# State parts stored by step and turned per span; feed-forward products moved behind the candidate; layer sums formed in the recurrence

## What was changed

The two parts of the state are written by step, 8 values side by side (`h_steps`), where before they lay 40 tokens apart (`h16`). Once a span ScalarE copies each part into `h16` in the layout that the feed-forward reads (`turn_parts`, 320 columns).

In a step, `ffn_up` and `ffn_down` now stand between the candidate's products and those of the kept state. Before, one `ffn_up` stood ahead of the candidate's products, and two `ffn_up` or two to three `ffn_down` between the high and low products of the kept state. Up to three stand there now, in other steps. In the last window some still stand ahead of the candidate.

The kept rows of the sum are formed in the recurrence: VectorE adds x to the block's output and the state to x, span by span, four additions of 160 columns in steps 36 to 39. The choice is then one predicated copy into x. In `dense`, the first 480 tokens of sequence 0 are chosen and split before the block of the last 32 tokens is ready; the comparison of the scores comes ahead of the low parts of the last tokens' hidden tiles; those tiles have 6 buffers instead of 2; the load of the activation table is moved behind the last split. Nine idle products of 512 columns follow the last step.

```diff
@@ gru, tensor @@
+                        beside_z, later = ffn_products(span, jj)
                         if jj < len(ahead):
...
-                        first, middle, end = up_products(span, jj)
                         if span:
-                            for n in range(first, middle):
+                            for n in beside_z[0]:
                                 ffn_up(span, n)
+                            for n in beside_z[1]:
+                                ffn_down(span, n)
                         pe.wait_ge(s_rhhi, m)
                         recur(2, q, jj, reset, 0)
                         pe.wait_ge(s_rhlo, m)
                         recur(2, q, jj, reset, 1).then_inc(s_cp, 1)
+                        if span:
+                            for n in later[0]:
+                                ffn_up(span, n)
+                            if later[1] and span < FINAL:
+                                pe.wait_ge(s_tz, m)
+                            for n in later[1]:
+                                ffn_down(span, n)
...
                             recur(0, nq, njj, kept, 0)
-                        if span:
-                            for n in range(middle, end):
-                                ffn_up(span, n)
-                            if down_products(span, jj)[1]:
-                                pe.wait_ge(s_z, m)
-                            for n in range(*down_products(span, jj)):
-                                ffn_down(span, n)
-                        if m < S:
                             pe.wait_ge(s_klo, m)
                             recur(0, nq, njj, kept, 1)
+                        else:
+                            keep_busy(nc, bank[5], ones_bf, idle_rows[:], 9)
@@ gru, which products in which step @@
+        UP = count([(0, 3, 3, 3, 3, 0)[jj] if jj < TERMS else (3, 3, 2, 2, 2, 0)[jj % TERMS] if jj < 4 * TERMS else 0 for jj in range(SPAN)])
+        DOWN = count([3 if jj in (17, 23) or 24 <= jj < 34 else 2 if jj >= 34 else 0 for jj in range(SPAN)])
@@ gru, scalar and vector @@
+                def turn_parts(span, x):
...
+                    nc.scalar.activation(h16[:, x, :, 0:LENGTHS[span]].rearrange("p c t -> p t c"),
+                                         h_steps[:, x, span % 2, 0:LENGTHS[span]], ACT.Copy).then_inc(s_turn, 1)
...
+                def add_to_block(span, d):
+                    dve.wait_ge(s_blk, 2 * KD * span + d + 1)
+                    v = steps_of(blk, span)[:, d]
+                    nc.vector.tensor_tensor(v, v, steps_of(xT, span)[:, d], ALU.add).then_inc(s_bx, 1)
+                def add_state(span, d):
...
+                    v = steps_of(xT, span)[:, d]
+                    nc.vector.tensor_tensor(v, v, steps_of(hist, span)[:, d], ALU.add)
@@ dense, vector @@
-                def choose(b, d):
+                def choose(b, d, a=0, z=S):
                     dve.wait_ge(s_m, b + 1)
-                    nc.vector.copy_predicated(hist[:, d, b], mask, blk[:, d, b]).then_inc(s_sel, 1)
-
-                def layer0(b, d):
-                    x = xT[:, d, b, 0:S]
-                    dve.wait_ge(s_sel, b * KD + d + 1)
-                    nc.vector.tensor_tensor(x, x, hist[:, d, b], ALU.add).then_inc(s_y, 1)
+                    nc.vector.copy_predicated(xT[:, d, b, a:z], mask[:, a:z], blk[:, d, b, a:z]).then_inc(s_y, 1)
...
-                for f in range(3):
-                    tail_low(f)
+                nc.vector.tensor_tensor(xT[:, :, :, at:S], xT[:, :, :, at:S], hist[:, :, :, at:S], ALU.add).then_inc(s_bx, 1)
                 compare(0)
-                for f in range(3, KH):
+                for f in range(4):
                     tail_low(f)
                 masked(0)
-                dve.wait_ge(s_tblk, S // SPAN * 2 * KD)
-                for d in range(KD):
-                    choose(0, d)
-                    layer0(0, d)
+                for f in range(4, KH):
+                    tail_low(f)
+                    if f < 4 + KD:
+                        choose(0, f - 4, 0, at)
                 for d in range(KD):
                     low_x(0, d)
+                dve.wait_ge(s_tblk, S // SPAN * 2 * KD)
+                nc.vector.tensor_tensor(blk[:, :, :, at:S], blk[:, :, :, at:S], x_last, ALU.add).then_inc(s_bx, 1)
+                dve.wait_ge(s_bx, 2)
+                for d in range(KD):
+                    choose(0, d, at, S)
+                low_last()
```

More of the change, by code:

```diff
@@ L41 @@
 AHEAD = 2
+FULLS = 6
 EPS = float(np.finfo(np.float32).eps)
@@ L162, in program @@
             n_last = B * tail
-            last_q = LAST // SPAN % 2
-            last_under = (w16_1, w16_2, lambda x, k: h16[:, x, last_q, k * B:(k + 1) * B, 0:tail],
+            last_under = (w16_1, w16_2, lambda x, k: h16[:, x, k * B:(k + 1) * B, 0:tail],
                           [[hid16[:, x, u, 0:n_last] for u in range(KH)] for x in range(2)],
-                          [full16[:, u, 0:n_last] for u in range(2)], blk, fsc, silu_c, b1, b2)
+                          [full16[:, u, 0:n_last] for u in range(FULLS)], blk, x_last, fsc, silu_c, b1, b2)
             dense(nc, sem, A, bank, xT, hist, ident, ones, ones_bf, wr_rep, br,
@@ L280, in gru @@
         s_fup, s_gelu, s_fhi, s_flo, s_fdn, s_blk = ffn_sems
-        s_silu = sem("cond_silu")
+        s_silu, s_turn = sem("cond_silu"), sem("state_parts_turned")
+        s_bx = sem("inputs_added_to_block")
         names = (("W_r", "U_r", "C_r", "b_r"), ("W_z", "U_z", "C_z", "b_z"), ("W", "U", "C", "b"))
@@ L303, in place, with part_of @@
             return j // SPAN, j % SPAN
-        def h16_of(p, j):
+        def part_of(p, j):
             if j < 0:
-                return h16[:, p, 1, :, SPAN - 1]
-            return h16[:, p, j // SPAN % 2, :, j % SPAN]
+                return h_steps[:, p, 1, SPAN - 1]
+            return h_steps[:, p, j // SPAN % 2, j % SPAN]
         def columns(span):
@@ L329, in shared_piece @@
             return [v[:, i * CHUNK + a:i * CHUNK + z] for v in (raw, shared_parts[0], shared_parts[1])]
-        FFN_HIGH_AT = ((0, 27), (0, 28), (0, 33), (0, 34), (0, 39), (1, 0), (1, 1), (1, 2))
+        FFN_HIGH_AT = ((0, 27), (0, 28), (0, 33), (0, 34), (0, 39), (1, 2), (1, 3), (1, 4))
         FFN_LOW_AT = [(0, at) for at in range(28, 40)] + [(1, at) for at in (0, 0, 1, 1, 2, 2, 3, 3, 4, 5, 6, 9, 14, 15, 20, 21, 26, 27, 32, 33)]
-        SHARED_HIGH_AT = [(span, at) for span in range(3, 7) for at in (0, 4)]
@@ L334, in gru @@
-        SHARED_LOW_AT = [(span, at) for span in range(3, 7) for at in (1, 2, 3, 4, 5, 6, 9, 14)]
+        SHARED_HIGH_AT = [(span, SPAN - 1) for span in range(3, 11)]
+        SHARED_LOW_AT = [(span, at) for span in range(4, 12) for at in range(LOWS)]
+        TURN_AT = (0, 1)
         GELU_AT = (9, 10, 15, 16, 21, 22, 27, 28)
         SPLIT_AT = ((10, 11), (12, 13), (16, 17), (18, 19), (22, 23), (24, 25), (28, 29), (30, 31))
-        BLOCK_AT, CLEAR_AT, CLEAR_FINAL_AT = (1, 2), (33, 34), 5
-        GELU_FINAL_AT = (3, 4, 6, 8, 12, 13, 18, 19)
@@ L339, in gru @@
[L339 to L357, removed]
+        BLOCK_AT, CLEAR_AT = (2, 3), (33, 34)
+        GELU_FINAL_AT = (5, 6, 9, 10, 13, 14, 17, 18)
+        SPLIT_FINAL_AT = ((6, 7), (8, 9), (10, 11), (12, 13), (14, 15), (16, 17), (18, 19), (20, 21))
@@ new lines, in gru, with count @@
+        BLOCK_FINAL_AT, CLEAR_FINAL_AT, BLOCK_LAST_AT = (2, 3), (4, 7), (26, 27)
+        ADD_BLOCK_AT, ADD_STATE_AT = (36, 37), (38, 39)
+        ADD_BLOCK_FINAL_AT, ADD_STATE_FINAL_AT = (22, 23), (24, 25)
+        ADD_BLOCK_LAST_AT, ADD_STATE_LAST_AT, KEEP_LAST_AT = (28, 29), (30, 31), 20
+        def count(steps):
+            at = [0]
+            for n in steps:
+                at.append(at[-1] + n)
+            return at
+        UP_TERMS = [(k, w, 0) for k in range(KD) for w in range(2)] + [(k, 0, 1) for k in range(KD)]
@@ new lines, in gru @@
+        TAIL = LENGTHS[FINAL]
+        NONE = [0] * (SPAN + 1)
+        UP = count([(0, 3, 3, 3, 3, 0)[jj] if jj < TERMS else (3, 3, 2, 2, 2, 0)[jj % TERMS] if jj < 4 * TERMS else 0 for jj in range(SPAN)])
+        DOWN = count([3 if jj in (17, 23) or 24 <= jj < 34 else 2 if jj >= 34 else 0 for jj in range(SPAN)])
+        UP_FINAL_BESIDE_Z = count([2 if 1 <= jj <= 16 else 0 for jj in range(TAIL)])
+        UP_FINAL_LATER = count([1 if 1 <= jj <= 16 else 0 for jj in range(TAIL)])
+        DOWN_FINAL_BESIDE_Z = count([2 if 17 <= jj < 24 else 0 for jj in range(TAIL)])
@@ new lines, in gru, with ffn_products @@
+        DOWN_FINAL_LATER = count([2 if 8 <= jj < 25 else 0 for jj in range(TAIL)])
+        def ffn_products(window, jj):
+            up_a, up_b = (UP_FINAL_BESIDE_Z, UP_FINAL_LATER) if window == FINAL else (NONE, UP)
+            down_a, down_b = (DOWN_FINAL_BESIDE_Z, DOWN_FINAL_LATER) if window == FINAL else (NONE, DOWN)
+            assert up_a[-1] + up_b[-1] == down_a[-1] + down_b[-1] == KH * TERMS
+            at = [v[jj] + w[jj] for v, w in ((up_a, up_b), (down_a, down_b))]
```

(102 more changed lines are left out.)

54 lines of the change are left out of this document (27 added, 27 removed).

## What the kernel has to compute

```python
def step(h, xs):                       # 512 steps, one after the other
    z = sigmoid(xzt + h @ U_z + vz)
    r = sigmoid(xrt + h @ U_r + vr)
    hh = tanh(xht + r * h @ U + vh)
    return (1.0 - z) * h + z * hh
...
weights = h @ w_r + b_r                # h: all states, [4, 512, 256]
selected = weights > top_k(weights, 256)[-1]
blk = gelu(h @ W1 + b1) @ W2 + b2      # 256 -> 1024 -> 256
x = x + where(selected, blk, h)
x = x + layer1(x)                      # a small mixture over 4 experts, then one over 64
```

## Baseline

| | |
|---|---|
| median of 3 runs | 2192.7 us (2191.93 to 2192.86) |
| profiled execution, its own time | 2195.69 us |
| span of the profile | 2193.8 us, 83018 instructions, granted clock 0.995 |
| busy: TensorE matmul / weight load | 2136.1 us (97%) / 2007.3 us (91%) |
| busy: VectorE / ScalarE / GpSimd | 1603.0 us (73%) / 1014.6 us (46%) / 432.7 us (20%) |
| copies of the state into `hist`, every 16 steps | first at 56.77 us, last at 1100.17 us |

### One profiled run, no edit

How to read it: one execution, slowest core, us unless ns; L and a number is a source line. 1 busy time by engine, 2 the same in 40 slices (tenths; PEclk the granted TensorE clock), 3 DMA queues, 4 the chain that set the end, 5 groups by cost and what they waited for, 6 DMA issues and landing times. The chain is left out here.

```text
span 2193.8 us, 83018 instructions
## 1 busy us (share of the span) xinstructions
PE 2136.1 (97%) x32790; PEld 2007.3 (91%) x32797; DVE 1603.0 (73%) x8952; ACT 1014.6 (46%) x3948; POOL 432.7 (20%) x593
## 2 busy tenths in 40 slices
PE   8999999999999999999979999999999999999997
PEld 7899999999999999999957888866999999999997
DVE  6887777877877877777845555494677777777775
ACT  3555555555555555555545767633222222222221
POOL 0000000000000000000000000254455555555553
PEclk9999999999999999999999999999999999999999
DMA  3001000000000000000000423211888888888882
GB/s 123 4 4 43 4 4 4 4 4 4 4 4 4 4 4 4 4 4 4 4 1 11 153 77 116 104 58 48 297 284 263 285 263 286 265 285 263 282 265 58
DMA packets 55559, 213.74 MB, mean 97 GB/s; under 512 B 11578, under 2 KB 40960, under 8 KB 46976
## 3 DMA queue, kind: packets, MB, share of 16 engines
q1 hardware_dynamic: 36276, 184.41, 22.9%
q0 software_dynamic: 17408, 23.61, 5.7%
q10 hardware_dynamic: 1484, 0.40, 0.1%
HBM read 192.82 MB, written 15.57 MB: 95 GB/s over the span
## 5 line engine op out<-in xcount | busy, mean ns | idle before, releaser
L1789 PE MATMUL bank<-xe,ring 128*128 128x160 f32 x3072 | 439.4, 300 | 0.7 <-DVE xe L1839 0.7
L1789 PEld LDWEIGHTS bank<-xe,ring 128*128 128x128 f32 x3072 | 423.7, 190 | 0.9 <-issue 0.9
L803 PE MATMUL bank<-keep_part,Us 128*128 128x4 f16 x6132 | 322.8, 170 | 0.8 <-DVE keep_part L711 0.4
L803 PEld LDWEIGHTS bank<-keep_part,Us 128*128 128x128 f16 x6132 | 306.1, 111 | 5.0 <-DVE keep_part L717 2.4
L1832 DVE STREAM_TRANSPOSE turned<-ye 32x64 f32<-32x64 f32 x1240 | 291.5, 235 | 16.2
L803 PE MATMUL bank<-raw,Us 128*128 128x4 f16 x6144 | 265.5, 170 | 2.3 <-DVE raw L741 1.7
L1817 ACT ACTIVATE gate_f<-bank 128x160 f32<-128x160 f32 x384 | 116.4, 303 | 288.1 <-PE bank L1789 280.5
L1744 POOL DMA_INDIRECT out_rows<-res,to_row x128 | 192.3, 1503 | 234.7 <-DVE res L1851 201.0
L803 PEld LDWEIGHTS bank<-raw,Us 128*128 128x128 f16 x6144 | 231.8, 104 | 3.0 <-DVE raw L741 2.5
L501 POOL TENSOR_TENSOR hist<-ring,unscale 128x128 f32<-128x128 f32 x32 | 17.0, 531 | 1081.4 <-DVE ring L735 1081.4
L471 ACT ACTIVATE r_h<-bank 128x8 f32<-128x8 f32 x512 | 92.8, 181 | 293.5 <-PE bank L803 293.5
(11 more groups left out here) (269 smaller groups left out, 4088.4 us busy)
## 6 DMA issues: line engine op xcount, KB each, us to landing
ring<-in_ew SPq DMA_DIRECT2D x64, 2304.0 KB
raw<-in_L_cond_ew SPq DMA_DIRECT2D x16, 1024.0 KB, 6.3
ctx_rows<-rows SPq DMA_DIRECT2D x2, 1280.0 KB, 6.7
dense_w<-in_L_ffn_W SPq DMA_DIRECT2D x2, 1024.0 KB, 9.4
dense_w<-in_L_cond_sw SPq DMA_DIRECT2D x2, 1024.0 KB, 6.3
out_rows<-orow SPq DMA_DIRECT2D x4, 512.0 KB, 3.9
out_rows<-res,to_row POOLq DMA_INDIRECT x128
xT<-in_xT SPq DMA_DIRECT2D x2, 864.0 KB, 10.4
```

The source lines that it names most:

```text
L803: last = nc.tensor.matmul(pre[g][q][:, jj, m, :], Us[:, g, p, k, m * P:(m + 1) * P], x[part][:, k * B:(k + 1) * B], start=False, stop=Fals ...
L1789: last = nc.tensor.matmul(bank[f % UPS][:, s_ * CAP:(s_ + 1) * CAP], w1[u][:, k, s_ * FFN + f * P:s_ * FFN + (f + 1) * P], xe[e % 2][:, k] ...
```

## Expected

One step's chain through TensorE, ScalarE and VectorE was taken to bound the recurrence. 2192.7 - 20 (recurrence) + 1 (turns, additions) - 8 (between stages) gave about 2165 us; predicted 2164 us, range 2152 to 2178.

## Timing with the edit

New time over old: 0.9847, so faster.

The changed kernel took 2158.62 us (median of 4 runs, 2157.7 to 2159.66) against 2192.31 us for the kernel before on the same chip: 33.7 us less, ratio 0.9847 with a 95% interval of 0.983 to 0.9864. The profiled execution took 2158.59 us, its span was 2156.8 us.

The account below looks back on a forecast made before the run.

Parts of the forecast that it names:

- Sixteen slow steps a span fall to the fast pitch: Recurrence: 16 steps of a 40-step span, with a feed-forward product ahead of the candidate, drop from 2.17 to 2.04 us.
- triples cost 0.02 us: Recurrence: steps with three feed-forward products grow from 8 to 22 a span, giving back 0.3 us at 0.02 us each.
- The queue that was feared ahead of the next step's first product: Recurrence: triples delay that product 0.15 us in 22 steps a span, 36 us lost against 28 won, about 2201 us.
- The contiguous state counts as nothing: Recurrence: laying the state's parts side by side gains nothing, since they are read off the longest wait.
- The turns and the additions fit in idle time: Recurrence: ScalarE's two turns and VectorE's four additions a span should fit in idle time; 1 us charged for all.
- Eight us between the recurrence and layer 1: Between the stages: faster scores, less choosing and splitting, more hidden buffers and the earlier comparison together save 8 us.
- 2 to 3 us of saving were forecast: Choosing, adding and splitting before layer 1, 1119.65 to 1123.92 us: only 32 tokens' worth stays, saving 2 to 3 us.
- 4 forecast: Between recurrence and layer 1: more hidden buffers and the earlier comparison should save 4 us more, an estimate.
- the idle products that keep TensorE's clock up: First scores after the recurrence, 3.75 us: idle products should keep the clock up and save nearly 2 us.

## Review

### Why the prediction was right

The time was forecast at 2164 us with a range of 2152 to 2178, and 2158.62 us was measured. The main cause was named rightly: a feed-forward product that stands ahead of the candidate's products sits on the chain from one step to the next, and behind them it runs while ScalarE and VectorE form the new step. With the state's layout set back to that of before, and all products behind the candidate, the recurrence took 1021.12 us from the first state copy to the last, against 1043.40 us before the change: 22.3 us. With one product a step put back ahead of the candidate, in 19 steps a span, 18.4 us of the changed kernel's gain were lost and the steps rose from 1.99 or 2.03 to 2.13 us. That the sum came so close is in part luck: two terms were wrong by 12 us each, in opposite directions. (The terms as written add up to 2165.7 us, a little above the 2165 and the 2164 stated.)

Point by point:

- *Sixteen slow steps a span fall to the fast pitch, triples cost 0.02 us, 20 us in all.* Right in the sum: 22.3 us. The price of a triple (a step with three feed-forward products behind the candidate) was too small. The queue that was feared ahead of the next step's first product did form, only shorter: TensorE starts that product 0.16 us after VectorE has written its operand when three feed-forward products stand ahead, 0.06 us after it when two do, and the step takes 2.03 us, not 1.99. That is 0.04 us, where 0.02 was estimated and 0.15 feared; over 22 triples in 11 spans some 10 us are still paid there (an estimate). The estimate leaned on one step of the kernel before, which took 2.09 us; the three steps behind it, loaded alike, took 2.04 us. With the state 40 tokens apart the triples' extra was only 0.01 us, 2.05 against 2.04.
- *The contiguous state counts as nothing, since it is read off the longest wait.* Wrong, and this is the step that failed in the argument. With otherwise the same program, parts that lie side by side instead of 40 tokens apart were worth 12.4 us (2159.43 against 2147.02 us). The argument looked at the reader alone. TensorE reads either layout at the same pace, a product every 27 ns; it is VectorE that writes the two parts faster, in 142 and 167 ns instead of 168 and 195, and with the strided writes TensorE's last products with the state wait for the second. Behind them stand the input product and then the candidate. So the step was 0.05 us longer with the parts apart in some 14 steps of 40, most of them with an input product and at most two feed-forward products, and 0.01 to 0.02 us longer in the others.
- *The turns and the additions fit in idle time, 1 us for all.* Wrong for the turns, ScalarE's two copies a span of the state into the layout that the feed-forward reads. A turn took 1.59 us where the idle time ahead of r was 0.44 to 0.81 us in the steps read before, and steps 0 to 2 of each span became longer. With its loops exchanged (written in runs, read at a stride) the turn took 0.77 us and the kernel 11.6 us less. VectorE's additions nearly fit: steps 36 to 39, which hold them, have a median of 1.99 us, against 2.04 us before. But five times the last one of a span met the state's copy on GpSimd, took 0.64 us instead of 0.32, and made the next step 0.2 us longer, about 1 us in all.
- The layout and the turn are the two wrong terms of the same size and of opposite sign: 12.4 us won by the layout, 11.6 us lost to the turn that the layout asked for. The sum came out close because of that, and that is luck.
- *Eight us between the recurrence and layer 1.* Right in the sum: 23.75 us became 15.69. With the old order of the dense stage's head and its two buffers put back alone the stretch took 23.71 us and the kernel 2166.51 us. From the last choice to the first tile 4.27 us fell to 0.90 (2 to 3 us of saving were forecast), and the other 4.7 us were won ahead of it (4 forecast). Wrong in one term: nearly 2 us were to come from the idle products that keep TensorE's clock up. The first scores did fall from 3.75 to 1.95 us, but the idle products and the last turns now stand ahead of them, and the scores end 5.07 us after the last state copy, before 4.63. With the shorter turn they start when the idle products end and finish 4.70 us after it: nothing was won there. No run left the idle products out.

What stays open: 2 to 3 of the 33.7 us were placed in no stage, and the recurrence's smaller changes (more buffers, other steps for the side work) were not separated from the place of the feed-forward.

### What to carry to other kernels

In a recurrence, put filler work where the other engines form the next operand, not where the chain passes the engine that runs the filler; compare the pitch of neighbouring steps with and without it to price the place. Before calling an operand's layout free, price the engine that writes it as well as the one that reads it, and follow the later of the two parts to the next product in the chain; here 26 and 28 ns of two writes became 0.05 us in a third of the steps, and next to nothing where another wait came last. And price a relayout by its own access pattern: look for a copy of that shape and stride in a trace, and set it against the idle time in one step, not against the engine's mean load.

### What the runs showed of the hardware

A ScalarE copy of 320 float16 columns took 464 ns with runs of 40 on both sides, 771 ns when it read every eighth element (16 bytes apart) and 1592 ns when it wrote every fortieth (80 bytes apart). The Trainium skill's page "SBUF — State Buffer", section "Door 1: The DMA port swizzle", says that the memory has lines of 16 bytes and that accesses which go to a new line each time pay for it; these runs agree, and add that here the strided write cost much more than the strided read, though at a wider stride too. VectorE's writes of the two state parts, 8 values each, fell from 168 to 142 ns and from 195 to 167 ns when the values lay side by side, while TensorE's products with them started 27 ns apart in both layouts. VectorE's addition of 160 columns took 0.32 us alone and 0.64 us each time it met a GpSimd copy of 0.51 us.

TensorE's clock was also not where the profile put it. In the run with the head as before, the idle products' weight loads start 0.42 to 0.43 us apart:

```profile
1075.98 0.15 PEld L52 LDWEIGHTS bank<-idle_rows,ones_bf 128*128 128x128 bf16 x1 [0.28 <-issue]
...
1076.41 0.15 PEld L52 LDWEIGHTS bank<-idle_rows,ones_bf 128*128 128x128 bf16 x1 [0.28 <-issue]
```

512 columns in 0.43 us are 1.2 columns a nanosecond, the pace of the lower level, 1.2 GHz. Products of the same size and type in the count, at 1086.14 us of the changed kernel, took 0.81 us for three, 0.27 us each at most. In the changed kernel the eight idle products that the trace holds took 3.47 us in all, while the row below shows a granted clock of 1.00 for the same time. That 1.00 is no measurement: the trace's first record of a granted clock, the full one, starts at 1079.6 us, when the idle products are nearly done, and a stretch without a record is shown as 1.00. In the kernel before the first record starts at 1104.8 us, when the first scores end. The idle products follow a recurrence whose last steps hold only products of 4 columns. So they were not keeping a high clock; they spent their time at the low one, and the scores behind them ran at the high one. Window of after (us; then busy time and count of each engine; granted clock, DMA share, GB/s):

```profile
1078.00:1080.00 2.00, 1.91 (x5) 0.45 (x3) 0.00 (x0) 1.45 (x2) 0.00 (x0) 1.00 0.00 0
```
